# Other slots for the weight loads of an attention kernel on eight cores

### What does this kernel compute?

```python
c_q = hidden_states @ w_q_down                       # 4096 -> 1536
q_nope = (c_q @ w_q_up_nope)                         # 32 heads of 128
q_rope = (c_q @ w_q_up_rope)                         # 32 heads of 64, then rotated
c_kv = hidden_states @ w_kv_down                     # 4096 -> 512
k_rope = (hidden_states @ w_k_rope)                  # one rotary key for all heads, rotated
q_lat = einsum('bhsd,hdr->bhsr', q_nope, wuk)
scores = (einsum('bhsr,btr->bhst', q_lat, c_kv) + einsum('bhsd,btd->bhst', q_rope, k_rope)) / sqrt(192)
probs = softmax(where(causal, scores, min))
out_lat = einsum('bhst,btr->bhsr', probs, c_kv)
out = einsum('bhsr,hdr->bhsd', out_lat, wuv)
...
xn = layernorm(x)
s = attention(xn) @ w_out
g = silu(xn @ (qweight * scales + scaled_zeros).T + bias)
x = x + s * g
```

### What does the change do?

A head's weights are asked for 6 groups of projections later, after slot 6 of the head two before it instead of after slot 1. A pair's rotary weights are asked for after slot 1 of the next, even head, ahead of that head's request for head weights, instead of after slot 3 of the odd head. The first of the first output weights has no wait of its own any more and follows the last request for a head's weights, in slot 6 of head 29; the second follows in slot 6 of head 30. Before, both came after slot 1 of head 30.

```diff
@@ def load_head(h):
                 if h >= 2:
-                    gp.wait_ge(pj_mm, own_groups_done(h - 2))
+                    gp.wait_ge(pj_mm, own_groups_done(h - 2) + 6)
                 gp.dma_start(out=wh[h % 2][:], in_=wh_t[h]).then_inc(wh_ld[h % 2], 16)
...
             for h in range(H - 2):
+                if h % 2 == 0 and 2 <= h <= 26:
+                    gp.wait_ge(pj_mm, own_groups_done(h))
+                    load_pair(h // 2 + 2)
                 load_head(h + 2)
-                if h % 2 == 1 and h <= 25:
-                    load_pair((h + 5) // 2)
...
-            gp.wait_ge(pj_mm, own_groups_done(30))
             load_outputs(0, 0)
+            gp.wait_ge(pj_mm, own_groups_done(30) + 5)
             load_outputs(0, 1)
             gp.wait_ge(pj_mm, own_groups_done(31))
```

### Where does the old version spend its time?

One profiled execution on the slowest core, in us unless ns is written; L12 is line 12 of the kernel. 1 busy time (PEld: TensorE's weight loads), 2 busy tenths in 40 slices (PEclk: granted clock), 3 DMA queues, 4 the chain that ended last, 5 costly groups with the idle time before them and its releaser, 6 DMA issues.

```text
span 2126.6 us, 40458 instructions; the slowest of 8 cores (2119.5 to 2126.6 us)
## 1 busy us (share of the span) xinstructions
PE 2069.8 (97%) x14842; PEld 1201.8 (57%) x15070; DVE 1046.0 (49%) x2214; ACT 690.4 (32%) x1065; POOL 91.5 (4%) x148
## 2 busy tenths in 40 slices
PE   4999999999999999999999999999999999999999
PEld 3787444666666666666666654444444444444444
DVE  5674000566666666666666654333444433344433
ACT  4575101455555555555555530000000000000000
POOL 1000000000000000000000010000000000000000
PEclk9999999999999999999999999999999999999999
DMA  9858942688988888998988899999898899889974
GB/s 253 243 199 182 186 74 46 130 128 137 137 138 137 137 137 137 136 137 136 137 136 129 139 257 221 207 189 188 197 191 192 195 198 194 189 189 188 197 175 107
DMA packets 586047, 352.37 MB, mean 166 GB/s; under 512 B 482688, under 2 KB 518144, under 8 KB 580224
## 3 DMA queue, kind: packets, MB, share of 16 engines
q1 hardware_dynamic: 521008, 227.59, 53.6%
q0 software_dynamic: 46272, 88.61, 25.8%
q10 hardware_dynamic: 18576, 33.56, 4.8%
HBM read 284.09 MB, written 25.17 MB: 145 GB/s over the span
## 4 chain that ended last, share of the span: by engine, by line
PE 94%; DMA 4%; issue 1%; DVE 0%; ACT 0%; SPq 0%; POOL 0%; ACTq 0%; DVEq 0%; POOLq 0%
PE ps_all L1387 21%; PE ps_all L1358 18%; PE ps_all L757 8%; PE ps_all L814 7%; PE ps_all L877 6%; PE ps_all L893 6%; PE ps_all L834 5%; PE ps_all L876 5%; PE ps_all L823 5%; PE ps_all L846 4%; PE ps_ka L693 2%; PE ps_kb L695 2%; PE ps_all L942 2%; DMA PT<-P 1%; DMA wkv_bf<-wkv_t 1%
## 5 line engine op out<-in xcount | busy, mean ns | idle before, releaser
L1358 PE MATMUL ps_all<-oT,wo_r 128*128 128x512 bf16 x1788 | 400.8, 379 | 1.9
L1089 DVE TENSOR_REDUCE negm<-ps_all 128x1 f32<-128x2048 f32 (+7 forms) x256 | 347.7, 1358 | 85.2 <-PE ps_all L877 70.8
L1162 ACT ACTIVATE P<-ps_all,negm 128x2048 bf16<-128x2048 f32 (+7 forms) x256 | 312.2, 1221 | 188.7 <-DVE negm L1089 183.7
L1358 PEld LDWEIGHTS ps_all<-oT,wo_r 128*128 128x128 bf16 x1824 | 178.5, 98 | 215.2 <-issue 0.2
L1431 ACT ACTIVATE g_t<-ps_all,bias 128x512 f32<-128x512 f32 x64 | 44.0, 687 | 780.8 <-PE ps_all L1387 741.5
L1473 DVE TENSOR_TENSOR g_t<-ps_all,g_t 128x512 f32<-128x512 f32 x63 | 43.6, 692 | 493.4 <-ACT g_t L1431 493.4
L1463 DVE TENSOR_SCALAR w_nat<-q_st,scz 128x128 bf16<-128x128 int32 x1024 | 268.4, 349 | 17.9 <-PE ps_x L929 14.8
L877 PE MATMUL ps_all<-krT,qr 128*128 128x512 bf16 (+1 forms) x640 | 224.4, 359 | 3.3
L876 PE MATMUL ps_all<-kn,qn 128*128 128x512 bf16 (+1 forms) x576 | 205.2, 356 | 1.3 <-ACT P L1162 1.3
L1086 DVE TENSOR_TENSOR ps_all<-ps_all,mask_sb 128x256 f32<-128x256 f32 x256 | 110.1, 430 | 165.3 <-PE ps_all L877 158.8
L814 PE MATMUL ps_all<-c_qT,wh 128*128 128x512 bf16 x736 | 174.4, 379 | 1.7
(11 more groups left out here) (102 smaller groups left out, 2125.6 us busy)
## 6 DMA issues: line engine op xcount, KB each, us to landing
q_st<-q_t SPq DMA_DIRECT2D x62, 1024.0 KB, 6.9
xa<-x_ln SPq DMA_DIRECT2D x32, 1024.0 KB, 8.1
wo_r<-wout_t POOLq DMA_DIRECT2D x64, 512.0 KB, 7.1
wh<-wh_t POOLq DMA_DIRECT2D x32, 640.0 KB, 8.7
x_t<-x_res ACTq DMA_DIRECT2D x64, 256.0 KB, 4.5
out_own<-x_t ACTq DMA_DIRECT2D x63, 256.0 KB, 3.8
wqd_bf<-wqd_t POOLq DMA_DIRECT2D x12, 1024.0 KB, 11.1
xn_scr<-xnT_own SPq DMA_DIRECT2D x1, 8192.0 KB, 53.7
```

Source lines behind the costliest of these rows:

```text
L1089: ve.tensor_reduce(negm[h % 2][:, p:p + 1], ps_all[:, 512 * fb:512 * fb + 256 * (i + 1)], axis=AX.X, op=ALU.max, negate=True).then_inc(s_m ...
L1162: ac.activation(P[p % 4][:, 0:256 * (i + 1)], ps_all[:, 512 * fb:512 * fb + 256 * (i + 1)], AF.Exp, bias=negm[h % 2][:, p:p + 1], accum_ou ...
L1358: mm = pe.matmul(bank(P_BANKS[u % 6]), wo_r[k][:, (K % 16) * 128:(K % 16) * 128 + 128], oT[:, K * NT + hf * 512:K * NT + hf * 512 + 512], ...
```

### How fast was the old version?

| what | before |
|---|---|
| median of 3 runs | 2128.9 us |
| profiled execution: its time; span of the slowest core (6) | 2128.21 us; 2126.6 us |
| spans of cores 0 to 7 | 2119.9, 2124.4, 2120.3, 2125.0, 2121.9, 2119.5, 2126.6, 2121.8 us |
| TensorE's wait for PT, 380 to 1300 us, cores 0 to 7 | 1.7, 3.5, 2.4, 6.4, 2.9, 2.4, 4.8, 2.7 us |
| TensorE busy over the span | 2069.8 us (97%) |
| TensorE busy between 648 and 754 us (106 us), cores 6 and 1 | 105.16 and 106.00 us |
| granted clock of TensorE, all cores | 0.997 to 0.999 |
| DMA share between 648 and 754 us, core 6 | 0.88, at 136 GB/s |
| load of a head's weights, median to landing | 7.9 us |

### Did it help?

Slower: a run takes 6.0% more time than it did.

The kernel after takes 2256.18 us at the median, 1.0598 times the time before (95% interval 1.0587 to 1.061): 127 us slower, where 4.5 us faster had been forecast.

The account below looks back on a forecast made before the run. TensorE was taken to bound the attention part. The time before, 2128.9 us, less 4.8 us of waits gave 2124.1; with 0.3 us left for remaining waits, 2124.4 us, range 2121.5 to 2128.6.

Parts of the forecast that it names:

- TensorE bounds the kernel there: In attention TensorE is busy 105 to 106 of every 106 us, so only a shorter wait for transposed probabilities gains.
- the two long waits of the slowest core: In core 6, two waits for transposed probabilities, 4.8 us together, go or nearly, once three loads leave their windows.
- In slot 6 the smaller blocks are turned: Head weights move to slot 6, where smaller blocks are turned, out of the slow transpositions' windows; no size given.
- The new place leaves a load of 8 us some 13 us: Head weights asked for in slot 6 still have about four slots, some 13 us, where a load takes 8 us.
- The strongest way to the other side: Slot-6 loads, and one output load, stretch slots 6, 7, 0: about 2133 us; over 0.2% slower had chance 0.07.

### Why was the prediction wrong?

The main cause: a head's weights (640 KB) were moved from slot 1 to slot 6, where their load runs beside the transpositions of the probabilities of slots 4 and 5. In a head of the trace before, these had 5.6 and 4.9 us between request and use and landed after 3.7 and 3.0; with the load beside them they landed after 7.9 and 8.0. TensorE then waited about once in each head, 87.6 us in all against 4.8 on the slowest core, and behind most of the waits its granted clock fell to half. The move of the head weights alone gave 1.077 times the time before, everything else of the change alone 1.000, and the whole change with the head weights in slot 3 instead of 6 gave 0.998.

- *TensorE bounds the kernel there, and only its waits for transposed probabilities can be won or lost.* This held, in the other direction. The 128.0 us that the slowest core lost (2254.6 - 2126.6) are 87.6 - 4.8 = 82.8 us more of these waits and the slow clock. The latter is seen against the changed kernel with the head weights moved back, whose clock hardly falls: the projection of queries was busy 211.2 us against 176.2 there, the matmuls with the probabilities 177.9 against 170.2, together 42.7. That makes 125.5 of 128.0.
- *The loads of heads 2 and 3 and a pair make the two long waits of the slowest core, and moving them saves 4.8 us.* Partly borne out. The first wait, at 398 us, stood in all eight cores before (1.7 to 3.2 us); it is gone in all eight after, and in all eight with the head weights in slot 3, and it is back in all eight (1.4 to 4.6 us) when the head weights alone are moved back. So it was made by a head's load. The second, 2.4 us at 434 us, stood in the slowest core and, with 1.0 us, in one other, and what made it was not shown. With the head weights in slot 3 the kernel ran at 0.998 (0.997 to 0.9991) of the time before, about 4 us, the size of the forecast, but that these waits are all of that gain was not shown either.
- *In slot 6 the smaller blocks are turned, so a head's load there costs no wait.* This is the step that failed: the forecast time had no term for new waits, and they came to 82.8 us and another 42.7 of slow clock. The step judged the place by the size of the blocks and not by the time from request to use. Slot 0's large block has 9.3 us in the trace before and landed after 6.4 with a head's load beside it; slot 4's has 5.6, since its request stands on the sync queue behind the turning of queries (which waits for VectorE) and of outputs. With the transpositions of slots 4 and 5 asked for ahead of the queries' and outputs', and the load still in slot 6, the ratio fell from 1.060 to 1.014. What was left then, 28.4 of 29.3 us, were waits for slot 0's transposition in the 13 heads that load a pair's rotary weights beside it. That slot 4's transposition had little time was to be read in the trace before, one head long.
- *The new place leaves a load of 8 us some 13 us.* True, and beside the point: no matmul waited for head weights after. It was the deadline of the load itself that was checked, not the deadlines of what it runs beside.
- *The strongest way to the other side: stretched transpositions of slots 6, 7 and 0, eight waits of 1 us, 2133 us.* The right kind of harm, with the wrong victims and size. It was slots 5 and 4, in nearly every head, 32 waits of 2.7 us, and the sum had no term for the clock: half the rate behind the waits added 42.7 us, half as much again as the waits.

That the wait follows the load's bytes is shown by the half load: with half of a head's weights left out it is 29.6 us in place of 87.6. With this agrees that, with the head weights alone moved, heads where a pair's 384 KB followed the head's 640 KB in slot 6 waited 4.9 us at the mean, against 3.1 in the others, though two of the others waited 7.2 and 9.1. The Trainium skill, "DMA: Bandwidth & Descriptors", section "Queues, rings and completion order", has each DMA engine take turns between its queues, a packet at a time. The landings of 7.9 and 8.0 us beside a load and 3.7 and 3.0 us without agree with that, though no run here looked at one engine's turns.

### What carries over to other kernels?

Before a load is moved, list the transfers that it will then run beside, and for each the time from its request to its use, from one pass of the loop; the one that this leaves least room decides, not the size of the transfers nor the load's own deadline. A wait count that is near nothing in a kernel bound by TensorE says that the present places fit, not that any other would: price a new wait once per pass of the loop, and add what the clock loses behind it. When requests are put in another order, make the list again: here slots 4 and 5 gained and slot 0 became late. Requests in one order on a queue move together, so a wait on one moves all that stand behind it.

### What did the runs show of the hardware?

- The clock multiplies waits unevenly. The query projection's matmuls took 379 ns at the mean where there was hardly a wait, and 433 ns with 32 waits of 2.7 us at the mean, the granted clock going to 0.50 behind a wait. With slot 4's transposition alone asked for ahead they took 412 ns (30 waits of 2.4 us), with slots 4's and 5's ahead 391 ns (16 waits of 1.8 us), and with half of the weights left out 382 ns (24 waits of 1.2 us). The last two waited the same in all, 29.3 and 29.6 us, the first of them in fewer and longer waits. The Trainium skill, "TensorE: Matmul & The Clock Gate", section "HAM oscillation — how this bites in real kernels", tells of a loop whose every pass waits for a DMA and so starts its next matmuls at the low clock. The trace after agrees as to the fall, 0.70, 0.50, 0.50 and 0.59 from 666 to 670 us, then 1.00; in that head the 12 matmuls right behind the first wait still ran at 1.00.
- A load beside a transposition also holds up the queue that asks for them: four requests took 10.01 us of the sync queue instead of 6.04. In that head it was the third that took longer, 5.07 us against 1.34, so only the fourth was asked for late. The two that came late for TensorE were asked for 1.6 us apart, against 1.5 before: they were late in landing, not in being asked for.
